# Carrying six of eight pairs of attention outputs through DRAM, with GpSimd as the divider

**Profile.** How to read it: one execution, slowest core, us unless ns; L and a number is a source line. 1 busy time by engine, 2 the same in 40 slices (tenths; PEclk the granted TensorE clock), 3 DMA queues, 4 the chain that set the end, 5 groups by cost and what they waited for, 6 DMA issues and landing times.

```text
span 308.1 us, 4760 instructions
## 1 busy us (share of the span) xinstructions
PE 291.3 (95%) x1735; PEld 152.4 (49%) x1735; DVE 219.6 (71%) x361; ACT 166.8 (54%) x327; POOL 99.6 (32%) x118
## 2 busy tenths in 40 slices
PE   7999999999999999999999999999979999999990
PEld 3544233333333343333343333354446789999980
DVE  7688889999989999899899999726785132322321
ACT  1134257787777887788877788776503212111200
POOL 6229600757348996000000000001017722222331
PEclk9999999999999999999999999999999999999998
DMA  7833630266994425825524530445123286011100
GB/s 207 311 81 109 196 82 27 71 153 256 308 258 157 153 72 199 269 61 182 164 71 146 189 120 24 136 176 181 58 68 104 88 244 222 27 33 34 34 31 29
DMA packets 25776, 41.05 MB, mean 133 GB/s; under 512 B 3669, under 2 KB 17269, under 8 KB 25626
## 3 DMA queue, kind: packets, MB, share of 16 engines
q1 hardware_dynamic: 23194, 32.75, 33.0%
q0 software_dynamic: 2560, 8.01, 8.4%
HBM read 29.85 MB, written 10.26 MB: 130 GB/s over the span
## 4 chain that ended last, share of the span: by engine, by line
PE 82%; DVE 9%; issue 2%; ACT 2%; DMA 2%; POOL 1%; SPq 0%; DVEq 0%; POOLq 0%; ACTq 0%
PE bank L1217 19%; PE bank L1245 18%; PE max_pair L1204 10%; PE max_pair L1490 9%; PE bank L1505 9%; DVE sb_negmax L838 4%; PE bank L1103 2%; PE max_pair L1072 2%; DMA sb_experts<-wmod_in 2%; PE bank L1447 1%; PE max_pair L1266 1%; PE bank L1126 1%; ACT sb_probs L709 1%; PE max_pair L1252 1%; DVE sb_stats L780 1%
## 5 line engine op out<-in xcount | busy, mean ns | idle before, releaser
L838 DVE TENSOR_REDUCE sb_negmax<-max_pair 128x2 f32<-128x1024 f32 x128 | 151.1, 1220 | 13.5 <-PE max_pair L1204 13.3
L709 ACT ACTIVATE sb_probs<-bank 128x512 f32<-128x512 f32 x250 | 130.2, 604 | 25.8 <-PE bank L1217 25.8
L1217 PE MATMUL bank<-sb_qx,sb_kx 64*128 64x512 f32 x250 | 85.2, 464 | 1.0 <-ACT sb_probs L709 0.9
L1245 PE MATMUL bank<-sb_probs,sb_vx 128*18 128x512 f32 x512 | 67.4, 598 | 0.7 <-ACT sb_probs L709 0.3
L1217 PEld LDWEIGHTS bank<-sb_qx,sb_kx 64*128 64x128 f32 x250 | 34.7, 184 | 63.8 <-ACT sb_probs L709 56.0
L1204 PE MATMUL max_pair<-sb_kx,sb_qx 62*128 62x512 f32 x256 | 57.2, 432 | 0.9 <-DVE sb_negmax L838 0.7
L564 POOL TENSOR_TENSOR sb_rstd<-sb_rstd,sb_minus_half 128x2 f32<-128x2 f32 x4 | 2.8, 712 | 106.2 <-DVE sb_rstd L979 106.2
L1204 PEld LDWEIGHTS max_pair<-sb_kx,sb_qx 62*128 62x128 f32 x256 | 24.9, 185 | 16.9 <-issue 6.8
L746 ACT ACTIVATE sb_late<-max_pair 128x512 f32<-128x512 f32 x16 | 9.6, 597 | 41.4 <-PE max_pair L1490 41.4
L1490 PE MATMUL max_pair<-sb_attn,sb_experts 128*128 128x128 f32 x256 | 29.8, 275 | 0.6 <-DVE sb_attn L1026 0.6
L1490 PEld LDWEIGHTS max_pair<-sb_attn,sb_experts 128*128 128x128 f32 x256 | 29.5, 192 | 1.0 <-issue 0.7
(11 more groups left out here) (186 smaller groups left out, 259.8 us busy)
## 6 DMA issues: line engine op xcount, KB each, us to landing
sb_experts<-w_in SPq DMA_DIRECT2D x16, 1024.0 KB, 5.1
sb_qx<-qx_scratch SPq DMA_DIRECT2D x30, 128.0 KB, 2.4
qx_scratch<-sb_experts POOLq DMA_DIRECT2D x2, 1024.0 KB, 4.9
sb_kx<-kx_scratch SPq DMA_DIRECT2D x30, 64.0 KB, 2.0
qx_scratch<-sb_experts POOLq DMA_DIRECT2D x3, 512.0 KB, 4.3
routed_scratch<-sb_experts POOLq DMA_DIRECT2D x1, 1040.0 KB, 6.5
sb_probs<-routed_scratch SPq DMA_DIRECT2D x8, 130.0 KB, 2.2
sb_x<-x_in SPq DMA_DIRECT2D x2, 512.0 KB, 4.6
```

The source lines that it names most:

```text
L709: nc.scalar.activation(probs[:, j % 2, i, :], tile_bank[n][:], ACT.Exp, scale=SCALE).then_inc(tile_taken, 1)
L838: nc.vector.tensor_reduce(negmax[:, g % 2, :, i, j], max_pair[n % 2][:], AX_X, ALU.max, negate=True).then_inc(slot_taken, 1)
L1217: nc.tensor.matmul(tile_bank[n][:], kx[rows_h, g % SLOTS, j * P:(j + 1) * P].bitcast(F32R), qx[rows_h, g % SLOTS, i // HALVES, :].bitcast( ...
L1245: last = nc.tensor.matmul(o_bank[32 * i:32 * i + WIDE, :], vx[:, at:at + WIDE], probs[:, j % 2, i, :], start=(j == 0 and g % 2 == 0), stop ...
```

**Old kernel.**

| what | value |
|---|---|
| median of 3 runs | 310.39 us |
| the profiled execution's own time, its span | 309.86 us, 308.1 us |
| busy over the span: PE, DVE, ACT, POOL | 95%, 71%, 54%, 32% |
| the same from 160 to 180 us (of 20 us) | 19.93, 18.32, 15.70, 0.00 us |
| the same from 200 to 210 us (of 10 us) | 9.73, 3.49, 6.65, 0.00 us |
| the same from 210 to 220 us (of 10 us) | 9.71, 6.98, 7.53, 1.44 us |
| granted TensorE clock in these stretches | 1.00 |
| DMA, mean of the engines, 160 to 180 us | 45% busy, 146 GB/s |
| 1 MB of expert weights, issue to landing | 5.1 us |
| 128 KB of queries, 64 KB of keys, issue to landing | 2.4 us, 2.0 us |

**Computes.**

```python
mod = silu(c) @ wmod                       # sa, ca, ga, sb, cb, gb of each batch
h = layernorm(x) * (1 + ca) + sa
Q, K, V = rope(h @ Wq.T + bq), rope(h @ Wk.T + bk), h @ Wv.T + bv
w = softmax(Q @ K.T / sqrt(8))             # 4 query heads share one key/value head
x = x + ga * ((w @ V) @ Wo.T + bo)
h = layernorm(x) * (1 + cb) + sb
x = x + gb * moe_top1(h)                   # w2[e] applied to gelu(h @ w1[e]), times the gate
```

**Change tried.** Pairs 0 to 5 no longer go through `transpose_o`, `norm` and `transpose_attn`. SyncE writes `osb` to a DRAM scratch, and in the next odd period reads back the denominators, spread over 128 partitions x 32, and the output rows, of which each partition gets one dimension of one head over 512 tokens. VectorE takes one reciprocal of 128x32 in step 1 of the even period after that; SyncE writes it to DRAM and reads it back with each head's row repeated on 8 partitions. GpSimd multiplies 64x512 elements for each pair straight into `attnT`. Pair 0 is sent in period 3 rather than 2; the reciprocals' two transfers stand ahead of the weights of their period. Pairs 6 and 7 keep the old way, with pair 7 in the tail. The tail's copies of three of the four `attnT` tiles go, and the first product with Wo lands in another bank.

```diff
@@ -37,6 +37,7 @@
     FAR = 4 * S
     TAGS = 4
     PARTS = 2
+    SENT = NG // 2 - 2
     COMBOS = PARTS * PARTS
     ROWS = COMBOS * HD
     ZERO_ROW = ROWS
@@ -56,6 +57,8 @@
     qx_dram = nc.dram_tensor("qx_scratch", (B * HQ, ROWS, T), F32, kind="Internal").ap()
     kx_dram = nc.dram_tensor("kx_scratch", (NG, ROWS, T), F32, kind="Internal").ap()
     routed_dram = nc.dram_tensor("routed_scratch", (E * CAP, D + TAGS), F32, kind="Internal").ap()
+    o_dram = nc.dram_tensor("o_scratch", (SENT, P, T), F32, kind="Internal").ap()
+    rec_dram = nc.dram_tensor("rec_scratch", (SENT, 2 * G, T), F32, kind="Internal").ap()
     x1_dram = nc.dram_tensor("x1_scratch", (S, D), F32, kind="Internal").ap()
 
     with ExitStack() as ctx:
@@ -165,6 +168,8 @@
         turn_sign = wbuf[:, 3 * CHUNK + 1:3 * CHUNK + 2]
         tile_words, tile_parts = b0_words + b1_words, [parts_0[:]] + b0_parts[1:] + b1_parts
         xn = pbuf[:, 0:S * D // P].rearrange("p (t d) -> p t d", t=NT)
+        o_rows, rec_rows = (attn[:, k].rearrange("p q t -> p (q t)") for k in range(2))
+        den = attn[:, 2, 0, 0:2 * G * T // P]
         hT = attn[:].rearrange("p a b c -> p (a b c)").rearrange("p (c s) -> p c s", c=DC)
 
 
@@ -257,8 +262,10 @@
         h2_norm, rT_saved, gate_tagged = map(
             sem, ("h2_norm", "rT_saved", "gate_tagged"))
         w_in = [sem(f"w_in{k}") for k in range(2)]
-        aT_done, aT_by_dve, aT_by_act, wo_done = map(
-            sem, ("aT_done", "aT_by_dve", "aT_by_act", "wo_done"))
+        aT_done, aT_by_pool, aT_by_act, wo_done = map(
+            sem, ("aT_done", "aT_by_pool", "aT_by_act", "wo_done"))
+        o_out, den_in, rec_done, rec_out = map(sem, ("o_out", "den_in", "rec_done", "rec_out"))
+        o_in = [sem(f"o_in{k}") for k in range(2)]
         var2_done, rstd2_done, h2_done, h2T_done, h2T_by_dve, h2T_by_act = map(
             sem, ("var2_done", "rstd2_done", "h2_done", "h2T_done", "h2T_by_dve", "h2T_by_act"))
         gate_pad, logits_T_done, logits_T_saved, h2_turned, h2_back = map(
@@ -312,8 +319,8 @@
                     next_tile(("exp", g, j, i))
                     if (j, i) == TURN_AT and g + 1 < NG:
                         next_tile(("shift", g + 1))
-                if j == 1 and g > 0 and g % 2 == 0:
-                    next_slot(("out", g // 2 - 1))
+                if j == 1 and g == 2 * (SENT + 1):
+                    next_slot(("out", SENT))
         next_slot(("out", NG // 2 - 1))
 
         fourth_from = tile_no_of["exp", NG - 2, 2, 0]
@@ -392,6 +399,39 @@
                     sp.dma_start(b1_words[n][1][d::HD], b1_words[n][0][(d + HD // 2) % HD::HD]).then_inc(turned_in[n], 16)
 
 
+            def send_out(pair):
+
+                sp.wait_ge(o_saved, pair + 1)
+                sp.dma_start(o_dram[pair], osb[:]).then_inc(o_out, 16)
+
+            def bring_out(pair):
+
+                half = P // 2 * (pair % 2)
+                by_row = o_dram[pair].rearrange("(i r) t -> i r t", r=P // G)[:, 0:WIDE].rearrange(
+                    "i (e r) t -> e i r t", e=2)
+                sp.wait_ge(o_out, 16 * (pair + 1))
+                for e in range(2):
+                    sp.dma_start(den[e * P // 2:(e + 1) * P // 2, :],
+                                 by_row[e, :, HD].rearrange("i (c t) -> i c t", c=P // G // 2)).then_inc(den_in, 16)
+                if pair >= 2:
+                    sp.wait_ge(aT_by_pool, pair - 1)
+                for e in range(2):
+                    sp.dma_start(o_rows[half + e * G * HD:half + (e + 1) * G * HD],
+                                 by_row[e, :, 0:HD]).then_inc(o_in[pair % 2], 16)
+
+            def repeat_rec(pair):
+
+                sp.wait_ge(rec_done, pair + 1)
+                sp.dma_start(rec_dram[pair].rearrange("h t -> (h t)").rearrange("(p t) -> p t", p=P),
+                             den[:]).then_inc(rec_out, 16)
+
+            def bring_rec(pair):
+
+                half = P // 2 * (pair % 2)
+                sp.wait_ge(rec_out, 16 * (pair + 1))
+                sp.dma_start(rec_rows[half:half + P // 2], rec_dram[pair].unsqueeze(1).to_broadcast(
+                    [2 * G, HD, T])).then_inc(o_in[pair % 2], 16)
+
             FIRST_WEIGHTS = NG - 2 * (E - 1)
 
             def period(g):
@@ -412,6 +452,13 @@
                     load_shift(g + 1)
                 if g == HKV:
                     sp.wait_ge(qx_by_pool[5], 16)
+                pair = (g - 2) // 2
+                if g % 2 == 0 and 0 < pair <= SENT:
+                    repeat_rec(pair - 1)
+                if g == 3 or (g % 2 == 0 and 0 < pair < SENT):
+                    send_out(pair)
+                if g % 2 == 0 and 0 < pair <= SENT:
+                    bring_rec(pair - 1)
                 if g < B_TILES:
                     turn_words(g)
                 n = g - FIRST_WEIGHTS
@@ -421,6 +468,8 @@
                         sp.dma_start(chunk.rearrange("p (t d) -> p t d", t=FT), w2_v[n // 2]).then_inc(w_in[1], 16)
                     else:
                         sp.dma_start(chunk.rearrange("p (c f) -> p c f", c=DC), w1_v[n // 2]).then_inc(w_in[0], 16)
+                if g % 2 and 0 <= pair < SENT:
+                    bring_out(pair)
 
             period(0)
             sp.wait_ge(rows_copied, 3)
@@ -526,6 +575,14 @@
             pool.wait_ge(kx_by_pool, 16 * PARTS)
 
 
+            def scale_out(pair):
+
+                half = slice(P // 2 * (pair % 2), P // 2 * (pair % 2 + 1))
+                pool.wait_ge(o_in[pair % 2], 48 * (pair // 2 + 1))
+                nc.gpsimd.tensor_tensor(attnT[pair // 2][half], o_rows[half], rec_rows[half],
+                                        ALU.mult).then_inc(aT_by_pool, 1)
+                pool.wait_ge(aT_by_pool, pair + 1)
+
             pool.wait_ge(rows_in, 16)
             pool.wait_ge(vo_bias_in, 16)
             sign = ga_bo[:].rearrange("p b d -> p (b d)")
@@ -536,6 +593,7 @@
                 link(nc.gpsimd.tensor_tensor(gate, gate, sign, ALU.mult))
                 link(nc.gpsimd.tensor_scalar(gate, gate, GATE_MIN, None, ALU.max))
                 link(nc.gpsimd.tensor_tensor(gate, gate, sign, ALU.mult))
+            scale_out(0)
             pool.wait_ge(wo_in, 32)
             for b in range(B):
                 nc.gpsimd.tensor_tensor(wo_ga[:, b], wo_sb[:], rows[:, 0, b].unsqueeze(1).to_broadcast([P, DC, D]),
@@ -556,6 +614,8 @@
 
             pool.dma_start(routed_dram.rearrange("(p e) d -> p e d", p=P),
                            zeros_row[:].unsqueeze(1).to_broadcast([P, E, D + TAGS])).then_inc(routed_zero, 16)
+            for pair in range(1, SENT):
+                scale_out(pair)
 
             for k in range(NT // 2):
 
@@ -697,6 +757,8 @@
             def save_o(pair):
 
                 act.wait_ge(pv_done, 2 * TB * (pair + 1))
+                if 0 < pair <= SENT:
+                    act.wait_ge(o_out, 16 * pair)
                 nc.scalar.copy(osb[:], o_bank[:]).then_inc(o_saved, 1)
 
             for g in range(NG):
@@ -723,7 +785,7 @@
                 nc.scalar.activation(e_b, e_b, ACT.Exp).then_inc(gate_exp, 1)
 
             gate_exps(0)
-            act.wait_ge(aT_done, 4)
+            act.wait_ge(aT_done, 1)
             nc.scalar.copy(attnT[3], bank[0][:]).then_inc(aT_by_act, 1)
             act.wait_ge(cols_saved, 1)
             act.wait_ge(h2T_done, DC + 1)
@@ -858,7 +920,7 @@
                 o = from_bank.rearrange("p (q i c) -> p q i c", q=TB, i=G)
                 dens = o[:, :, :, 0:WIDE].rearrange("p q i (e c) -> p q i e c", e=2)[:, :, :, :, HD]
                 nc.vector.reciprocal(rden[:], dens).then_inc(rden_done, 1)
-                dve.wait_ge(rden_done, pair + 1)
+                dve.wait_ge(rden_done, pair + 1 - SENT)
                 for e in range(2):
                     u = (2 * pair + e) % SLOTS
                     last = nc.vector.tensor_tensor(
@@ -880,8 +942,11 @@
                             take_max(*maxima_of(g, j), i)
                     if j == 0 and g + 1 < NG:
                         split_max(g + 1)
-                    if j == 1 and g > 0 and g % 2 == 0:
-                        norm(g // 2 - 1, max_pair[slot_no_of["out", g // 2 - 1] % 2][:, 0, :])
+                    if j == 1 and g == 2 * (SENT + 1):
+                        norm(SENT, max_pair[slot_no_of["out", SENT] % 2][:, 0, :])
+                    if j == 1 and g % 2 == 0 and 0 < g // 2 - 1 <= SENT:
+                        dve.wait_ge(den_in, 32 * (g // 2 - 1))
+                        nc.vector.reciprocal(den[:], den[:]).then_inc(rec_done, 1)
 
             for g in range(NG - 1):
                 period(g)
@@ -962,9 +1027,6 @@
                 nc.vector.tensor_tensor(g_one[:, 7, ts], number, over, ALU.add).then_inc(slot_kept, 1)
 
 
-            for c in range(DC):
-                dve.wait_ge(aT_done, c + 1)
-                nc.vector.tensor_copy(attnT[c], bank[c][:]).then_inc(aT_by_dve, 1)
             dve.wait_ge(cols_done, 1)
```

(23 more changed lines are left out.)

**Effect.** Run time went down by 0.68%.

The changed kernel takes 308.43 us (median of 5 runs, 307.61 to 309.38); the kernel before took 310.66 us beside it (median of 5, 309.79 to 311.09). The ratio is 0.9932 with a 95% interval of 0.9904 to 0.996: faster by 0.7%, or 2.2 us. The direction was as forecast and the time lies inside the range, but the gain is only half of the 4.2 us that the sum gave, so the sum is wrong somewhere.

A forecast was written before the change was run, and what follows sets the result against it. The prediction took TensorE to set the pace where the change acts. Its terms, -3.3 us in the loop, -1.5 us in the last two periods and +0.6 us for ScalarE, gave -4.2 us, so 306.2 us, range 304.8 to 308.8 us.

The forecast's parts named there:

- the sum: Whole kernel: -3.3 us for loop transposes, -1.5 us for the last two periods, +0.6 us for ScalarE, -4.2 us in all.
- 6 x 0.55 us: Pair-output steps: taking out four transposes shortens each from 3.36 to 2.81 us, six times, 3.3 us on the path.
- 0.6 us for ScalarE's save: Steps where ScalarE saves a pair: it loses the slack the transposes gave, 0.1 us for each of six pairs.
- all of it would reach the end: Where the change acts: TensorE sets the pace, the chain of waits runs through its matmuls alone, savings counted to the end.
- The 1.5 us for twelve transposes back: Last two periods: twelve of sixteen transposes back go, 1.8 us by count, taken as 1.5 us; TensorE busy 9.7 of 10 us.
- 2.42 us for a step's exponentials: ScalarE in a loop step: four exponentials of 0.605 us, plus 0.58 us where it saves a pair, 3.0 us in all.
- That the new transfers cost nothing: The pairs' transfers: small beside 1 MB of weights at DMA engines 45% busy, results due a period later, so no cost.
- The danger that the prediction named: Step 1 of even periods: late denominators stop VectorE, then TensorE, 1.2 us for each of six pairs, 313 us; slower had 0.11.

The follow-up runs named there:

- the same moves: Kernel before the change, with the zeros behind the division of pair 6 and period 3's shift rows ahead of group 6's load: 310.19 us, ratio 0.9989.
- the moved kernel: Changed kernel with GpSimd's 1 MB of zeros behind its six products and period 3's shift rows ahead of group 6's load: 307.2 us, ratio 0.9896.

**Why the prediction had the direction right and the size wrong.**

**The main cause of the gain is TensorE's own time.** Taking four output transposes out of step 1 of six even periods shortened that step from 3.36 to 2.88 us and the period from 11.23 to 10.73 us, 0.50 us each and 3.0 us in all. With four such transposes put back and nothing else the step took 3.37 us again. With VectorE's two products put back instead it stayed at 2.89 us. The prediction counted 6 x 0.55 us less 0.6 us for ScalarE's save, 2.7 us; the steps gave 3.0 us. Its 0.55 us was 0.07 us too much: the even step's product with the values takes 1.05 us instead of 0.98 us with or without the transposes. The 0.6 us for ScalarE did not show: between 142 and 160 us no ScalarE work stands on the changed kernel's chain. The times of whole executions say less than the steps: with the six steps' transposes back the kernel took 309.46 us, about 1.0 us more than the changed one by ratios whose intervals overlap.

**The step that failed is that all of it would reach the end.** The prediction took TensorE to set the pace everywhere from period 2 on, because the chain of waits that it read, from 140 to 195 us, ran through matmuls alone. That stretch is clean in both kernels. Earlier ones are not: in period 4 TensorE waited 0.75 us and in period 8 another 0.38 us for 8 KB of shift rows, and these even periods took 11.52 and 11.13 us, not 10.73. The 0.42 us gained by period 2 was down to 0.08 us in period 4. The rows let TensorE go on there at 86.28 us, in the kernel before at 85.87 us, so they took back the gain so far and 0.4 us more, and the saved transposes of that period gave 0.5 us back. The kernel before lost a little too, 0.36 us of it in period 6, where a VectorE cast stood behind GpSimd, and there the changed kernel gained more than its 0.50 us. At the shift's transpose of period 14 the gain stood at 2.33 us.

**The 1.5 us for twelve transposes back was too much.** Measured from period 14 to the logits it brought 3.20 - 2.33 = 0.87 us. Eight of the transposes gave that. The other four lay in a step that ScalarE sets. The chain of waits before the change, in that step (L1257 is the transpose):

```profile
212.88 0.98 PE bank L1245 x8
213.86 0.59 PE max_pair L1257 x4
214.45 0.42 PE max_pair L1217
214.87 0.42 PE bank L1217 x3
215.29 0.98 PE bank L1245 x8
```

And after it, without the transposes:

```profile
209.68 0.98 PE bank L1305 x8
210.66 0.43 PE max_pair L1277
211.09 1.00 PE bank L1277 x3
212.09 0.98 PE bank L1305 x8
```

Both last 2.41 us, which is four exponentials at 0.60 us; the 0.59 us of the transposes became 0.58 us in which the next score tiles wait. The prediction had the number for it (2.42 us for a step's exponentials) and used it only for the loop.

**Behind attention the full gain of 3.2 us did not get through.** The first hidden product of the experts came 3.19 us earlier, but expert 1's routed rows, which go through eight scatters, DRAM and a load, came late by 0.91 us. From the last scatter to the load's issue it took 2.2 us in the kernel before and 2.9 us in the changed one, and 2.2 to 2.8 us over five other executions with eight scatters. It was 2.2 us in the three that had the loop's transposes on TensorE and 2.6 to 2.9 us in the four that had not; why is not shown. In the kernel before the rows landed at 249.00 us and TensorE began on them at 249.04 us, so there was no room. With one scatter fewer the wait went, 6.24 instead of 7.32 us for the stretch. The median with seven scatters, 308.08 us, can't confirm the 0.9 us (its 95% interval is 2 us wide). The prediction never looked behind attention.

**The account of the profiled executions:** 3.0 us in the steps; less 0.79 and 0.40 us in periods 4 and 8; plus about 0.6 us by which the other periods came out nearer to their clean lengths than before, period 6 above all; less 0.1 us that the changed kernel was behind before period 2; that is the 2.3 us at period 14. Then plus 0.87 us at the end of attention and less 0.92 us at the routed rows, which leaves 2.3 us, against 2.2 us between the two spans.

**That the new transfers cost nothing was not refuted.** With all of them left out the kernel took 308.58 us, no better than 308.43 us, and still waited for shift rows, in periods 3 and 8; the two ratios' intervals leave room for about 1 us either way. So transfers that the kernel had before can by themselves hold up a TensorE that arrives earlier. The clearest one is GpSimd's 1 MB of zeros. It was issued at 120.8 us before, 4.15 us ahead of the shift rows, and at 122.5 us after, 1.2 us ahead of them. Of the 3.0 us by which they moved together 1.75 us is GpSimd's, which now multiplies a pair first (1.30 us), and 1.2 us is that TensorE came earlier; so this loss is in part a price of the new product on GpSimd, which the prediction had at nothing because GpSimd is idle after 120 us. With the zeros moved behind attention, period 8 fell from 11.13 to 10.73 us, and the kernel took 307.2 us; the kernel before with the same moves took 310.19 us, where it gains nothing that can be measured. That they stand 3.0 instead of 2.2 us apart fits a loss to old transfers, though the two ratios' intervals leave room from 1.4 to 4.3 us, and in the one profiled execution of the moved kernel the loop was 0.6 us longer, not shorter, for a wait in period 5. The Trainium skill says on its page DMA: Bandwidth & Descriptors, under "Issuing engines are not separate DMA queues", that transfers started by different engines run on the same 16 DMA engines and interleave. The trace agrees: from 123 to 129 us GpSimd's queue took 52% and SyncE's 24% of the engines' time, and SyncE's 8 KB took 4.95 us beside GpSimd's zeros.

**The danger that the prediction named exists.** It was that VectorE stops for denominators that are queued behind weights. In the profiled execution of the changed kernel it did not happen. In three of its four variants with the pairs' trips it did (the two transfers moved; one scatter left out; TensorE's work put back), once each and only for the first pair, by 1.22, 1.01 and 0.68 us in period 4. The next period took 11.61, 11.42 and 10.67 us, against 10.60 us in the changed kernel. So it costs up to 1.0 us where it happens, and how often it happens to the changed kernel itself one profiled execution can't tell. In the first of the three the pair's write to DRAM took 4.15 us and its read 4.86 us. Sent only in period 3, the first pair has to make that write and read in a stretch where SyncE's queue fills 81 to 100% of the DMA engines' time (80 to 88 us).

**What stays open.** Period 4's late rows were not cleared by issuing them 1.9 us earlier. Between 80 and 88 us only SyncE's queue is at work in the changed kernel and it fills the engines, with 1 MB of weights issued at 78.8 us in front of the rows; that these weights are what the rows wait behind was only argued. No run moved them. It also stays open how much of period 4's loss is the new work's and how much a faster TensorE's: with TensorE's six steps as slow as before the rows still came later than before, TensorE went on at 86.48 instead of 85.87 us, and the loop ended 0.55 us behind the kernel before. That points to some price of the pairs' new way, from one execution of each kernel. And the division of the loss among its places rests on one profiled execution of each kernel; no run gave it all back.

**What to carry to other kernels.**

Before counting a saving of the busiest engine in full, look at every period it will pass and at the stage behind it for the transfers that end just in time: a transfer that doesn't land earlier turns saved engine time into waiting, and the chain of waits of the slower kernel does not show it. Put the duration of each other engine's work in a step beside the step's new length; where they are equal (2.41 us here), the rest of the saving is gone. And when a change of 1% is judged, read distances between repeated instructions in the trace: where nothing waits for a transfer they repeat to about 0.02 us, while times of whole executions of one kernel spread by 0.6 to 4.3 us.

**What the runs showed that I had not expected.**

The same 8 KB of shift rows, issued at 82.21 us or at 80.30 us, let TensorE go on at 86.28 and 86.23 us. Where the DMA engines are filled by one queue, the time of issue of this small load said nothing about its landing.

VectorE's cast of 128x16 elements takes 0.17 us as a rule, but in single periods between 99 and 112 us it took 0.64 to 1.21 us in six of these eight profiled executions. VectorE's timeline and then GpSimd's in the kernel before:

```profile
110.86 0.70 DVE L850 CAST sb_negparts<-sb_negmax 128x16 fp32r<-128x16 f32 x1
```

```profile
108.89 2.64 POOL L541 TENSOR_TENSOR sb_wo_ga<-sb_experts,sb_mod_rows 128x512 f32<-128x512 f32 x2
```

GpSimd's product ends at 111.53 us and the cast at 111.56 us: it stood until the other was through, and TensorE's period 6, whose chain of waits runs through this cast, took 11.59 instead of 11.24 us. The 1.22 us reductions over score tiles in PSUM never stretched (1.23 us at most in any of these traces), not beside GpSimd either. The Trainium skill's page SBUF — State Buffer says, under "SBUF: two separate sides", that VectorE, in some of its instructions, and GpSimd share one pair of SBUF ports under an exclusive lock, held for a whole instruction. The trace agrees, by the two ends 0.03 us apart. It bears on this change, as each pair adds a product of 1.30 us on GpSimd: in the kernel with TensorE's work put back a cast at 166.51 us took 0.58 us, and in three other variants one at 186 to 187 us took 0.63 to 0.98 us. Each ended 0.03 us behind one of these products.
